# Adding a window's earlier sums: from an adding DMA of GpSimd to a load, an identity product and a store on ScalarE's queue

## The diff under test

GpSimd no longer touches the window. At the end of every second step ScalarE's queue loads the window's 128 rows of `acc0` into `so_far`, once the store of the window before has landed. TensorE adds `so_far` to the placed sums by a product with the identity, 512 columns and the count. ScalarE copies the total to the staging buffer and its queue stores it over the rows.

```diff
-            def add_sums(g, s, w, first=False):
-                row = window_row(g)
-                pool.wait_ge(bm.staged, w + 1)
-                if not first:
-                    pool.wait_ge(bm.added, w * 16)
-                hold(pool)
-                pool.dma_start(acc0[bass.ds(row, P), :], stage_b[:, s, :], accum_op=ALU.add).then_inc(bm.added, 16)
...
             # stage_sums, on ScalarE
                 nc.scalar.activation(stage_b[:, s2, D:AW], psum[:, 2, 2:3], ACT.Copy).then_inc(bm.staged, 1)
+                row = act.snap(row_reg, min_val=0, max_val=N_NODES - 1)
+                act.wait_ge(bm.staged, w + 1)
+                hold(act)
+                act.dma_start(acc0[bass.ds(row, P), :], stage_b[:, s2, :]).then_inc(bm.added, 16)
+
+            def load_window(w, first=False):
+                act.reg_mov(row_reg, act.value_load(meta_row[0:1, bass.ds(2 * w + START, 1)], min_val=0,
+                                                    max_val=N_NODES - 1))
+                row = act.snap(row_reg, min_val=0, max_val=N_NODES - 1)
+                if not first:
+                    act.wait_ge(bm.added, w * 16)
+                    hold(act)
+                act.dma_start(so_far[:, :], acc0[bass.ds(row, P), :]).then_inc(b_so_far, 16)
...
             # b_round, on ScalarE, behind copy_sums_b, load_idx, load_feat and store_hidden of an odd step
+                    if s % 2 == 1:
+                        w1 = i * 2 + (s - 1) // 2
...
+                            load_window(w1)
...
             # place_unit, on TensorE
+                nc.tensor.matmul(psum[:, 3, :], pick[:, s, P:], sums_sb[:, s % 2, 0:D],
+                                 start=not final, stop=False, skip_group_check=True)
                 if final:
+                    pe.wait_ge(b_so_far, (w + 1) * 16)
+                    nc.tensor.matmul(psum[:, 3, :], ident[:, :], so_far[:, 0:D], start=False, stop=True,
+                                     skip_group_check=True)
...
+                    last = nc.tensor.matmul(psum[:, 2, 2:3], ident[:, :], so_far[:, D:AW], start=False, stop=True,
+                                            skip_group_check=True)
                     last.then_inc(bm.placed, 1)
```

More of the change, by code:

```diff
@@ L32 @@
 NW = NG // 2
-B_SLOTS, B_LAG = 4, 5
+B_SLOTS = 4
 D_SLOTS = 4
@@ L84, in gnn_kernel @@
         sums_sb = sb("sums_sb", [P, 2, D + 2])
+        so_far = sb("so_far", [P, AW])
         work = sb("work", [P, KC * D + D + 2 * AW + 2 * TJ * D])
@@ L261, in gnn_kernel @@
         bm = EdgeSemsB("b", B_SLOTS)
+        b_so_far = sem("b_window_in")
         class OverflowSemsB:
@@ L576, in step_b @@
                     pool.wait_ge(bx.summed, n_steps(pool, bx) * TJ + TJ)
-                if known and k == B_LAG:
+                if known and k == B_SLOTS:
                     pool.wait_ge(bx.added, n_steps(pool, bx) * 16 + 16)
                     pool.sem_inc(bx.done, 1)
-                if s % 2 == 1 and not (known and k < B_LAG):
-                    add_sums(k - B_LAG, (s - B_LAG) // 2 % 2, i * 2 + (s - B_LAG) // 2, first=known and k == B_LAG)
                 gather_waits(bm, i, s, k, bm.summed, TJ)
@@ L586, in step_b @@
                     add_before(bx, acc0, stage_x, n_steps(pool, bx), 1)
-            steps_ahead(B_LAG // 4 + 1, step_b)
-            for w in range(NW - B_LAG // 2, NW):
-                add_sums(2 * w, w % 2, w)
+            steps_ahead(2, step_b)
             pool.wait_ge(bm.added, NW * 16)
@@ L669, in general_b @@
                 nc.scalar.activation(stage_x[:, D:AW], psum[:, 2, 0:1], ACT.Copy).then_inc(x_.staged, 1)
+            row_reg = act.alloc_register("row_of_window")
             def load_idx(k, s):
@@ L761, in b_round @@
                             store_hidden(k - 3, (s - 3) % 4)
+                    if s % 2 == 1:
+                        w1 = i * 2 + (s - 1) // 2
+                        if first and k == 1:
+                            act.wait_ge(bx.done, 1)
+                            load_window(0, first=True)
+                        elif first and k == 3:
+                            load_window(1)
+                        else:
+                            load_window(w1)
                     if s == 3:
@@ L1201, in place_unit @@
                     pe.wait_ge(bm.staged, w)
-                last = nc.tensor.matmul(psum[:, 3, :], pick[:, s, P:], sums_sb[:, s % 2, 0:D],
-                                        start=not final, stop=final, skip_group_check=True)
+                nc.tensor.matmul(psum[:, 3, :], pick[:, s, P:], sums_sb[:, s % 2, 0:D],
+                                 start=not final, stop=False, skip_group_check=True)
                 if final:
+                    pe.wait_ge(b_so_far, (w + 1) * 16)
+                    nc.tensor.matmul(psum[:, 3, :], ident[:, :], so_far[:, 0:D], start=False, stop=True,
+                                     skip_group_check=True)
                     for u in range(2):
-                        last = nc.tensor.matmul(psum[:, 2, 2:4], pick[:, s - 1 + u, P:], sums_sb[:, u, D:],
-                                                start=(u == 0), stop=(u == 1), skip_group_check=True)
+                        nc.tensor.matmul(psum[:, 2, 2:4], pick[:, s - 1 + u, P:], sums_sb[:, u, D:],
+                                         start=(u == 0), stop=False, skip_group_check=True)
+                    last = nc.tensor.matmul(psum[:, 2, 2:3], ident[:, :], so_far[:, D:AW], start=False, stop=True,
+                                            skip_group_check=True)
                     last.then_inc(bm.placed, 1)
```

## What the kernel has to compute

```
h      = relu(layernorm(x))
deg    = segment_sum(1, dst)
agg    = segment_sum(h[src], dst)                       # first aggregation
h0     = h @ W_self + b_self + (agg / max(deg, 1)) @ W_neigh
x      = x + prelu(layernorm(h0) * gamma + beta) + h
h      = relu(layernorm(x))
x      = x + second_layer(h, edge_attrs, dst, src)      # small net per edge, products, second sum
```

## Baseline

| what | value |
|---|---|
| profiled execution, its own time | 3015.91 us |
| span of the profile | 3014.3 us |
| busy over the span: PE, PEld, DVE, ACT, POOL | 90%, 47%, 64%, 41%, 61% |
| 700 to 900 us: PE, ACT, POOL busy of 200 us | 174.44, 127.91, 156.57 us |
| 700 to 900 us: granted clock, DMA share, rate | 0.91, 0.92, 262 GB/s |
| 340 to 500 us: granted clock, DMA share, rate | 0.97, 0.89, 243 GB/s |

### Profiler output for the unedited kernel

How to read it: one execution, slowest core, us unless ns; L and a number is a source line. 1 busy time by engine, 2 the same in 40 slices (tenths; PEclk the granted TensorE clock), 3 DMA queues, 4 the chain that set the end, 5 groups by cost and what they waited for, 6 DMA issues and landing times.

```text
span 3014.3 us, 67620 instructions
## 1 busy us (share of the span) xinstructions
PE 2705.8 (90%) x18336; PEld 1431.0 (47%) x18337; DVE 1940.7 (64%) x4640; ACT 1237.2 (41%) x3294; POOL 1836.4 (61%) x1891
## 2 busy tenths in 40 slices
PE   6992988898888888988859999999999999999886
PEld 3441444444444444444735555555555555555554
DVE  4552001223344567778349999999999999999443
ACT  3441666666666666665522222222222222222211
POOL 1113777777777777776036666666666666666222
PEclk9996999999999999989979999999999999999998
DMA  7773888998999999999357777777777787777332
GB/s 228 249 250 100 229 237 244 251 253 254 262 263 270 267 282 284 283 271 269 145 188 209 205 205 205 205 206 205 205 207 206 202 209 204 204 207 205 75 81 61
DMA packets 337670, 646.85 MB, mean 215 GB/s; under 512 B 101876, under 2 KB 158020, under 8 KB 337512
## 3 DMA queue, kind: packets, MB, share of 16 engines
q0 software_dynamic: 163600, 492.24, 60.6%
q1 hardware_dynamic: 107400, 112.08, 12.5%
q10 hardware_dynamic: 66640, 42.18, 4.5%
HBM read 500.72 MB, written 145.58 MB: 214 GB/s over the span
## 4 chain that ended last, share of the span: by engine, by line
PE 60%; issue 10%; POOL 9%; DMA 8%; ACT 5%; DVE 4%; ACTq 2%; POOLq 2%; DVEq 0%; SPq 0%
PE psum L1300 14%; PE psum L1321 8%; PE psum L1368 7%; PE psum L1311 7%; PE psum L1350 6%; DMA rows_alone<-table,src_idx 5%; POOL rows_alone L508 5%; PE psum L1214 4%; PE psum L1228 4%; POOL work L508 3%; PE psum L1185 3%; PE psum L1202 2%; PE psum L1276 1%; DVE stats L899 1%; PE psum L1339 1%
## 5 line engine op out<-in xcount | busy, mean ns | idle before, releaser
L508 POOL DMA_INDIRECT rows_alone<-table,src_idx x824 | 812.7, 986 | 533.3 <-issue 295.4
L508 POOL DMA_INDIRECT work<-table,src_idx x784 | 772.1, 985 | 320.8 <-issue 218.4
L1300 PE MATMUL psum<-big 64*128 64x512 f32 x1648 | 472.4, 648 | 31.7 <-DMA big<-hidden 18.7
L1090 DVE TENSOR_TENSOR big<-psum,rows_alone 128x768 f32<-128x768 f32 x432 | 409.2, 947 | 0.0
L1090 DVE TENSOR_TENSOR big<-psum,work 128x768 f32<-128x768 f32 x392 | 371.4, 947 | 0.0
L1228 PE MATMUL psum<-net 128*128 128x256 f32 (+1 forms) x1176 | 359.0, 426 | 3.0 <-ACT net L721 2.1
L1004 DVE TENSOR_SCALAR deg<-late 128x1 f32<-128x1 f32 x49 | 7.4, 150 | 524.6 <-DMA late<-acc 524.6
L1321 PE MATMUL psum<-big 128*32 128x256 f32 x4704 | 290.2, 380 | 0.0
L1077 DVE SCALAR_TENSOR_TENSOR big<-iota_n,big 128x128 f32<-128x128 f32 x784 | 270.3, 345 | 11.1 <-DMA big<-in_attr_cols 11.1
L835 ACT ACTIVATE big<-psum 128x128 f32<-128x128 f32 x109 | 30.3, 278 | 584.9 <-POOLq L523 538.1
L1228 PEld LDWEIGHTS psum<-net 128*128 128x128 f32 (+1 forms) x1176 | 195.8, 192 | 120.5 <-issue 104.5
(11 more groups left out here) (164 smaller groups left out, 3657.1 us busy)
## 6 DMA issues: line engine op xcount, KB each, us to landing
out<-big POOLq DMA_DIRECT2D x109, 256.0 KB, 4.2
big<-hidden SPq DMA_DIRECT2D x206, 128.0 KB, 2.0
acc<-work POOLq DMA_DIRECT2D x98, 256.5 KB
hidden<-net ACTq DMA_DIRECT2D x98, 256.0 KB
acc<-late POOLq DMA_DIRECT2D x53, 256.5 KB, 3.4
rows_alone<-table,src_idx POOLq DMA_INDIRECT x824, 3.6
late<-acc SPq DMA_DIRECT2D x49, 256.5 KB
work<-in_x SPq DMA_DIRECT2D x49, 256.0 KB, 3.3
```

The lines of the kernel that those rows point to most:

```text
L508: nc.gpsimd.indirect_dma_start(rows[s][:, j * D:(j + 1) * D], None, table, bass.IndirectOffsetOnAxis(ap=src_idx[s][:, j:j + 1], axis=0)).t ...
L1090: nc.vector.tensor_tensor(u.rearrange("p (a m c) -> p a m c", a=2, m=4)[:, :, 1:4, :], w[:, 2 * MUL:].rearrange("p (a c) -> p a c", a=2).u ...
L1300: nc.tensor.matmul(psum[:, 2 * i2 + a, :], h3_in[part, s, i2 * P:(i2 + 1) * P], w4_sb[part, :], start=True, stop=True).then_inc(x_.weights, 1)
```

## A guess before measuring

GpSimd was taken to pace the first aggregation, TensorE close behind. Added waits and products of 9.2 us a round, less idle time and faster loads, were taken as 5 us over 49 rounds, about 250 us slower: 3270 us, range 3120 to 3420.

## Measured

Change in run time: +15.9%.

The changed kernel takes 3500.56 us (four runs, 3480.02 to 3512.27) against 3017.47 us; the ratio is 1.1594, with an interval of 1.1529 to 1.1658. It is 483 us slower, about twice what was forecast, and outside the range. The profiled execution has a span of 3510.6 us.

A forecast was written before the change was run, and what follows sets the result against it.

The forecast's parts named there:

- TensorE stands for 5.6 us at one pair of a round and 1.6 us at the other: First aggregation, before the identity product: TensorE waits for the window's load, about 5.6 us, or 1.6 us behind the self product.
- a discount for faster loads, and for the 2.5 us of idle time of before: Set against 9.2 us a round on TensorE: some 2.5 us already idle and faster-landing loads, leaving 5 us a round.
- The rest of TensorE's work takes as long as before: Implicit in the first aggregation's sum: its 9.2 us a round on TensorE count only load waits and identity products.
- The identity products add 1.0 us each: On TensorE in the first aggregation: two identity products a round, about 1.0 us each, within the 9.2 us.
- GpSimd sets the pace, and the change takes 2.6 us a round off it: First aggregation: GpSimd's gathers and adds fill about 23.4 us a round; the change removes about 2.6 us of that.
- Store, load, product and copy form one chain from pair to pair: First aggregation: overlapping windows make each pair's store, load, product and copy follow the last pair's; no separate size given.

## Review

### Why the prediction was wrong in size

The forecast was slower, by about 250 us, because a load would stand in front of TensorE twice in each round of the loop (four groups of edges, so two pairs with one window each; 49 rounds). It came out 483 us slower. The main cause is that load: with the identity products fed from constant buffers, so that TensorE waits for no load, the kernel took 3115.24 us instead of 3500.56, so 385 of the 483 us are the wait and what the wait brings with it. Moving the load ahead of ScalarE's copy of the odd step's sums, with the same waits, gave 3195.03 us; so most of it is the place at which ScalarE issues the load.

- *TensorE stands for 5.6 us at one pair of a round and 1.6 us at the other.* Right in kind, a little high: 248.5 us in 41.75 rounds are 6.0 us a round, 4.9 us for the longer wait of a round and 1.0 us for the shorter. The loads landed in 4.4 us (median), where the forecast used 6.4 us, read from one load on SyncE's queue before; the slower stage moved 196 GB/s instead of 263, but that the rate is the reason was not tested. The forecast had a discount for faster loads, and for the 2.5 us of idle time of before. On idle time alone it was not low: 6.0 - 2.7 = 3.3 us more.
- *The rest of TensorE's work takes as long as before.* This is the step that failed, a term that the sum left out. TensorE's busy time rose from 20.2 to 27.6 us a round, where only the 2.0 us of the identity products were forecast: 4.0 of the 7.4 us are these products, partly at the low clock, and the rest is work that was there before. After a wait of 3.58 us the granted clock was 0.50, the lower of its two levels (1.2 of 2.4 GHz), through 6 us of work, and the net's six instructions took 3.22 instead of 1.75 us; the stage's mean clock fell from 0.93 to 0.78. With the wait filled by products that add nothing the clock was 0.93 again, TensorE's own work 22.8 us a round, and the time 3346.07 us: 4.8 us a round, about 230 us in all by this window, are the clock. The Trainium skill's "TensorE: Matmul & The Clock Gate", in its section "HAM oscillation — how this bites in real kernels", describes a loop in which TensorE falls back to the lower clock in each wait for a DMA, so that the work behind it starts slow every time. The trace agrees for the longer wait of each round, with 0.50 to 0.53 behind it; behind a wait of 0.97 us the clock stayed at 1.00.
- *The identity products add 1.0 us each.* Right for the 512 columns at the higher clock: where nothing was waited for they took 2.05 us a round. The count's column had no price in the sum and took another 0.7 us there. In the changed kernel, partly at the low clock, both together took 4.0 us a round. With products that waited for nothing the kernel was 59 us slower than with neither products nor wait.
- *GpSimd sets the pace, and the change takes 2.6 us a round off it.* Nothing of that came back on balance. With the loads and stores left on ScalarE's queue, but without products and without the wait, the kernel took 3056.05 us, 41 us more than before, although GpSimd no longer added anything. TensorE's wait for gathered rows fell away (41.4 us in 900 us for one of the two row buffers), and its wait for ScalarE's staging copy rose from 56.0 to 108.8 us: reading the row, waiting and issuing the load had put 1.3 us into ScalarE's order ahead of that copy. That wait was 2.9 to 3.1 us once a round, and behind it TensorE again ran slow, with a granted clock of 0.51 to 0.66; of the 1.0 us lost a round 0.8 us are busy time. Whether GpSimd had set the pace before is open, as this run adds work to ScalarE too.
- *Store, load, product and copy form one chain from pair to pair.* Named, but not what bound the changed kernel: there the load went out at 826.92 us although the store before it, issued at 816.56 us, was down by about 820 us at the median landing time of 3.5 us. The chain came into force once the load was moved forward. One pair then took 14.6 us from store to store, 11.7 of them the store and the load, and the time stayed 80 us above that of the kernel that waits for no load.

So the 483 us are about 385 for the wait, 59 for the products, priced where nothing waits, and 41 for the work moved into ScalarE's order less what relieving GpSimd gave; they add up to 485, as the runs were compared with a time before of 3015.35 us. Of the 385 us some 230 come by way of the clock. This is an estimate from one window and rather high, as the window's 10.6 us a round would make 519 us of the whole loss; the kernel with the filled wait got 154 us back. How much the relief of GpSimd would bring with the load and the store on a queue that nothing else waits for was not tried.

### What to carry to other kernels

A DMA that TensorE waits for is placed by what it depends on, not by where its code is convenient: here the store before it had landed, by the median landing time, nearly 7 us before the load went out, because a copy that itself waits for TensorE stood in front of it. The Trainium skill's "DMA: Bandwidth & Descriptors", in its rules for kernel authors, says to issue a DMA early and wait for it late; the run with the load moved forward agrees, with 305 us. A wait of some microseconds that recurs is priced with the work behind it at the lower clock, here about 4.8 us a round on top of 3.3 us of more standing. Work moved to an engine in the handover counts at its place in that engine's order, however idle the engine is on average.

### What was unexpected of the hardware

Work without use made the kernel faster: 4.7 us a round of products with a zero matrix, put inside the wait, brought the granted clock from 0.78 to 0.93 and took 154 us off. Loads of the same size, 256.5 KB, landed at very different times: those that TensorE waits for in 2.9 to 7.7 us within one stage of the changed kernel. VectorE's loads of `acc0` on SyncE's queue had a median landing time of 2.7 us in the changed kernel at 196 GB/s, 4.1 us in the kernel that waits for no load at 260 GB/s, and 5.7 us in the one with the load moved forward at 245 GB/s. They were later where more was moved, but not in the order of the rates, so the rate alone does not set it.
